# Last stage of a two-layer block with a mixture of experts: expert rows asked for at once, result stored in pieces of 512 tokens

## The chip, the cores and the metric

One core of one Trainium2 chip runs the whole kernel in one launch. The metric is device time in microseconds (us), the median over runs; lower is better.

## What is computed

The input is x, 256 channels by 64 x 64 places, which is 4096 tokens of 256 channels. The reference, cut to what matters here:

```
x = x + attention(layernorm_over_channels(x))        # 8 heads, 4096 x 4096 scores
t = tokens(x)                                        # (4096, 256)
n = layernorm(t)
probs = softmax(n @ router_w.T); top 2 of 8 experts, gates renormalised
t = t + sum over the two chosen e of gate_e * (silu(n @ w1[e].T) * (n @ w3[e].T)) @ w2[e].T
result = t transposed back to (256, 64, 64)
```

The change touches only the last line and the gated sum: `X1 + gate0 * y0 + gate1 * y1`, turned from token rows to channel rows.

## The kernel before

All arrays are float32 except where the kernel splits operands into float16 pairs. The stages run one after another, each in a block of its own in which the five engines have instruction streams of their own, kept together by semaphores; a block ends with all engines meeting.

- Attention (lines 75 to 640) takes about two thirds of the time. It leaves X1, the tokens after the first residual, in on-chip memory: 128 tokens on the partitions, 32 tiles of 256 channels.
- `route` (line 664) normalises, picks two experts per token, and sorts the (token, expert) pairs into 71 tiles of 128 rows. It loads the expert weights WX (line 725, 16 transfers of 682 KB with rows of 2728 bytes) and W2X (lines 732 and 733, rows of 1024 bytes), and stores the normalised tokens to `normed` in DRAM (line 729, 4 transfers of 1024 KB with rows of 1024 bytes). All of these are issued by SyncE (SP).
- `experts` (line 999) runs the 71 tiles. GpSimd (POOL) fetches the rows of a tile and scatters its results with an indirect DMA (line 1024) to `expert_out` in DRAM, so that token s finds its first expert's row at 1 + s and its second's at 1 + 4096 + s. The block ends when the last of these has landed, since the next stage reads `expert_out`.
- `combine` (line 1173) is the stage that changes. It handles NT = 32 tiles of 128 tokens, in NW = 8 chunks of TW = 4 tiles (W = 512 tokens). POOL asks for the rows: for each chunk two transfers of 512 KB (line 1191, rows of 1 KB) into one of NB = 3 buffers of Y, and from the fourth chunk on it waits until VectorE has consumed the chunk three back (line 1189). VectorE (DVE) makes each tile in two `scalar_tensor_tensor` instructions: `fin = Y0 * gate0 + X1` (line 1201) and `fin = Y1 * gate1 + fin` (line 1203), the second after the first has finished. fin has two buffers, given free when TensorE (PE) has read them (line 1200). PE turns the tile in two 128 x 128 transposes into one of two PSUM banks (line 1212), each free when ScalarE (ACT) has copied it (line 1210). ACT copies 128 x 256 elements to fo (line 1221), which has two buffers; it waits until the store that last used the buffer has landed (line 1220). SP stores each tile (line 1227): 128 KB, 256 rows of 512 bytes, a row of a partition's 128 tokens in each of the two channel halves.

The order of the work is written out by hand in these loops; no planner is involved. The buffers' wait lines in the code:

```
1188  if n >= NB:
1189      g.wait_ge(fin_r, (n - NB + 1) * TW)
1199  if t >= 2:
1200      v.wait_ge(o_ps, t - 1)
1209  if t >= 2:
1210      pe.wait_ge(o_cp, t - 1)
1219  if t >= 2:
1220      s.wait_ge(o_out[t % 2], 16 * (t // 2))
```

Of the kernel before, what the change touches and what calls it, by code (L numbers as in the profile page):

```python
# [7 lines left out]
F32, F16, I32 = mybir.dt.float32, mybir.dt.float16, mybir.dt.int32  # L8
ACT = mybir.ActivationFunctionType
ALU = mybir.AluOpType  # L10
X = mybir.AxisListType.X

P = 128
C = 256
S = 4096
NH, D = 8, 32
CK = C // P
HALF = 4
W = 512
NW = S // W  # L20
NT = S // P
TW = W // P
# [618 lines left out]
def phase_c(nc, sb, sem, ps, ident, rwt, X1, st, mv, w1, w2, w3, normed, expert_out, out_v):  # L641

    with ExitStack() as c:
        gate = sb("gate", [P, 2, NT], F32, c)
        source = sb("source", [P, NA], I32, c)
        target = sb("target", [P, NA], I32, c)
        expert = sb("expert", [1, NTS], I32, c)


        with ExitStack() as wts:  # L650
            WX = sb("WX", [P, 2 * E + AHEAD, CK, H], F32, wts)
            WS = WX[:].rearrange("p m k h -> p (m k h)").bitcast(F16).rearrange("p (m a k h) -> p m a k h", a=2, k=CK, h=H)
            unscale = sb("unscale", [P, 1], F32, wts)

            W2X = sb("W2X", [P, 2 * E + 1, HK, C], F32, wts)
            W2S = W2X[:].rearrange("p m k c -> p (m k c)").bitcast(F16).rearrange("p (m a k c) -> p m a k c", a=2, k=HK, c=C)
            hscale = sb("hscale", [P, 1], F32, wts)
            yscale = sb("yscale", [P, 1], F32, wts)
            route(nc, sb, sem, ps, ident, rwt, X1, st, mv, gate, source, target, expert, WX, WS, unscale, W2X, W2S, hscale, yscale, w1, w2, w3, normed)
            experts(nc, sb, sem, ps, ident, source, target, expert, WS, unscale, W2S, hscale, yscale, normed, expert_out)  # L660
        combine(nc, sb, sem, ps, ident, X1, gate, expert_out, out_v)
# [510 lines left out]

def combine(nc, sb, sem, ps, ident, X1, gate, expert_out, out_v):

    NB = 3
    out_of = [expert_out[1 + i * S:1 + (i + 1) * S, :].rearrange("(t p) c -> p t c", p=P) for i in range(2)]
    with ExitStack() as c:
        Y = sb("Y", [P, NB, 2, TW, C], F32, c)
        fin = sb("fin", [P, 2, C], F32, c)
        fo = sb("fo", [P, 2, CK, P], F32, c)  # L1180
        y_in = [sem(f"y_in{b}", c) for b in range(NB)]
        part, fin_r, o_ps, o_cp = [sem("f_" + n, c) for n in ("part", "fin_r", "o_ps", "o_cp")]
        o_out = [sem(f"o_out{b}", c) for b in range(2)]
        with nc.Block() as block:
            @block.gpsimd
            def _(g):
                for n in range(NW):
                    if n >= NB:
                        g.wait_ge(fin_r, (n - NB + 1) * TW)
                    for i in range(2):  # L1190
                        g.dma_start(Y[:, n % NB, i], out_of[i][:, n * TW:(n + 1) * TW]).then_inc(y_in[n % NB], 16)  # L1191

            @block.vector
            def _(v):
                for t in range(NT):
                    n, m = divmod(t, TW)
                    if m == 0:
                        v.wait_ge(y_in[n % NB], 32 * (n // NB + 1))
                    if t >= 2:
                        v.wait_ge(o_ps, t - 1)  # L1200
                    v.scalar_tensor_tensor(fin[:, t % 2], Y[:, n % NB, 0, m], gate[:, 0, t:t + 1], X1[:, t], ALU.mult, ALU.add).then_inc(part, 1)  # L1201
                    v.wait_ge(part, t + 1)
                    v.scalar_tensor_tensor(fin[:, t % 2], Y[:, n % NB, 1, m], gate[:, 1, t:t + 1], fin[:, t % 2], ALU.mult, ALU.add).then_inc(fin_r, 1)  # L1203

            @block.tensor
            def _(pe):
                for t in range(NT):
                    pe.wait_ge(fin_r, t + 1)
                    if t >= 2:
                        pe.wait_ge(o_cp, t - 1)  # L1210
                    for k in range(CK):
                        m = pe.transpose(ps[:, t % 2, k * P:(k + 1) * P], fin[:, t % 2, k * P:(k + 1) * P], ident[:])  # L1212
                    m.then_inc(o_ps, 1)

            @block.scalar
            def _(s):
                for t in range(NT):
                    s.wait_ge(o_ps, t + 1)
                    if t >= 2:
                        s.wait_ge(o_out[t % 2], 16 * (t // 2))  # L1220
                    s.activation(fo[:, t % 2], ps[:, t % 2, 0:C].rearrange("p (k m) -> p k m", k=CK), ACT.Copy).then_inc(o_cp, 1)  # L1221

            @block.sync
            def _(sp):
                for t in range(NT):
                    sp.wait_ge(o_cp, t + 1)
                    sp.dma_start(out_v[:, :, t * P:(t + 1) * P], fo[:, t % 2]).then_inc(o_out[t % 2], 16)  # L1227
                for b in range(2):
                    sp.wait_ge(o_out[b], 16 * (NT // 2))


# [25 lines left out]
```

## Time and profile before

| | us |
|---|---|
| median of 3 runs | 2032.15 (2031.64 to 2032.99) |
| profiled execution, its own time | 2030.63 |
| its span, first to last instruction | 2028.8 |
| last stage, from its first instruction (1964.67) to the end | 64.1 |

The span is what the trace covers; 1.83 us of the profiled execution's time lie around it. Positions such as 1964.67 are microseconds from the span's start. PE, DVE, ACT, POOL and SP are TensorE, VectorE, ScalarE, GpSimd and SyncE; "SPq" and "POOLq" are the issuing queues of SP and POOL; PEclk is the granted clock of TensorE, where 1.00 is 2.4 GHz and 0.50 is 1.2 GHz. "Landing" is the completion of a DMA as the semaphore reports it. DMA share is the mean busy share of the core's 16 DMA engines.

### The profile page before, as it was taken

The numbers are of one execution on the slowest core, as the hardware profiler recorded it, in microseconds if no ns is written. First come the engines' busy times: TensorE is split into PE (matmuls) and PEld (weight loads), VectorE is DVE, ScalarE is ACT, GpSimd is POOL, SyncE is SP. The second block draws the span as 40 slices with busy tenths as digits, with TensorE's granted clock in tenths as the row PEclk, the third lists the DMA queues.
The fourth block names the chain that finished last, engine by engine and source line by source line (L and its number), as shares of the span: only waits on it lengthen the run. The fifth ranks groups of instructions, "written<-read, shape, count | busy, mean of one in ns | idle before, by whom it ended". The sixth has DMA issues, their size and how long they took to land. (4 is left out here: it accounts for less than half of the span.)

```text
span 2028.8 us, 47507 instructions
## 1 busy us (share of the span) xinstructions
PE 1787.3 (88%) x17921; PEld 874.8 (43%) x17922; DVE 1566.7 (77%) x1629; ACT 1255.6 (62%) x1604; POOL 191.9 (9%) x203
## 2 busy tenths in 40 slices
PE   6985999999999999999999999871579999999963
PEld 3443233333333333333333333371457676666741
DVE  6665999999899999998998999976944455445544
ACT  2443899898997998988989989533522222222212
POOL 5001000000000000000000000000013322332221
PEclk8998999999999999999999999855589999999985
DMA  1222000000000000000000000091001111111135
GB/s 52 62 69 55 19 10 10 12 10 10 20 3 20 10 11 12 10 10 17 4 21 10 7 15 10 2 359 55 0 27 41 39 39 41 41 39 39 41 98 174
DMA packets 54851, 77.22 MB, mean 38 GB/s; under 512 B 9120, under 2 KB 39408, under 8 KB 54672
## 3 DMA queue, kind: packets, MB, share of 16 engines
q1 hardware_dynamic: 45120, 47.21, 7.8%
q0 software_dynamic: 9552, 27.54, 4.4%
q8 instruction: 124, 2.03, 0.4%
q14 instruction: 55, 0.45, 0.1%
HBM read 44.04 MB, written 17.69 MB: 30 GB/s over the span
## 5 line engine op out<-in xcount | busy, mean ns | idle before, releaser
L567 ACT ACTIVATE Pb<-ps 128x1024 f32<-128x1024 f32 x1024 | 961.5, 1057 | 118.7 <-PE ps L444 109.3
L624 DVE TENSOR_TENSOR sums<-sums,Pb 128x2048 f32<-128x2048 f32 x432 | 989.3, 2290 | 58.9 <-ACT Pb L567 45.0
L444 PE MATMUL ps<-Q,K 98*32 98x512 f16 x8216 | 542.1, 384 | 52.3 <-ACT Pb L567 34.6
L453 PE MATMUL ps<-Pb,V 128*32 128x512 f32 x4096 | 532.0, 596 | 0.0
L444 PEld LDWEIGHTS ps<-Q,K 98*32 98x32 f16 x8216 | 179.6, 96 | 543.0 <-ACT Pb L567 357.1
L1057 PE MATMUL ps<-WX,xt 128*128 x1704 | 272.1, 309 | 11.0 <-issue 9.1
L1112 ACT ACTIVATE hT<-ps 128x512 f16<-128x512 f32 (+1 forms) x142 | 61.9, 487 | 340.4 <-PE ps L1064 340.4
L1140 DVE TENSOR_TENSOR hT<-ps,hT 128x512 f16<-128x512 f32 (+1 forms) x142 | 72.6, 553 | 192.9 <-ACT hT L1112 192.9
L1057 PEld LDWEIGHTS ps<-WX,xt 128*128 128x128 f16 x1704 | 147.2, 97 | 131.9 <-issue 30.8
L453 PEld LDWEIGHTS ps<-Pb,V 128*32 128x32 f32 x4096 | 124.4, 111 | 105.7 <-issue 1.5
L1074 PE MATMUL ps<-W2X,hT 128*128 x1278 | 151.4, 273 | 1.2 <-ACT hT L1112 1.2
L1074 PEld LDWEIGHTS ps<-W2X,hT 128*128 128x128 f16 x1278 | 124.9, 98 | 15.4 <-issue 1.4
L737 POOL MEMSET W2X<- 128x2048 f32 x1 | 1.8, 1809 | 1121.8 <-POOLq L403 1121.8
L1024 POOL DMA_INDIRECT expert_out<-y,target x71 | 70.1, 987 | 308.4 <-DVE y L1146 308.4
L1134 DVE SCALAR_TENSOR_TENSOR hh<-ps,hscale,sg 128x512 f32<-128x512 f32 (+1 forms) x142 | 74.7, 568 | 17.7 <-ACT sg L1106 10.7
L1019 POOL DMA_INDIRECT xs<-normed,source x72 | 69.9, 971 | 147.2 <-SPq L1026 117.7
L996 PE MATMUL ps<-XH 128*128 128x72 f32 x128 | 36.1, 438 | 45.4 <-DVE XH L919 45.4
L1106 ACT ACTIVATE sg<-ps,unscale 128x512 f32<-128x512 f32 (+1 forms) x142 | 70.1, 555 | 8.7 <-PE ps L1057 8.7
L339 PE MATMUL ps<-xc,wq 128*128 128x512 f32 x128 | 61.8, 629 | 12.2 <-ACT qraw L276 12.2
L461 PE MATMUL ps<-Pb,ones 128*32 128x512 f32 x512 | 65.9, 592 | 0.0
L1212 PE MATMUL ps<-ident,fin 128*128 128x128 f32 x64 | 18.9, 433 | 48.3 <-ACT fo L1221 32.2
L1064 PE MATMUL ps<-ident,hh 128*128 128x128 f32 x426 | 58.1, 273 | 0.0
(210 smaller groups left out, 1294.2 us busy)
## 6 DMA issues: line engine op xcount, KB each, us to landing
WX<-in_w SPq DMA_DIRECT2D x16, 682.0 KB, 10.9
Y<-expert_out POOLq DMA_DIRECT2D x16, 512.0 KB, 5.5
K<-kl SPq DMA_DIRECT2D x96, 64.0 KB, 2.0
Q<-X SPq DMA_DIRECT2D x192, 32.0 KB, 1.8
W2X<-in_w SPq DMA_DIRECT2D x8, 640.0 KB
xin<-in_x SPq DMA_DIRECT2D x8, 512.0 KB, 3.4
xres<-in_x SPq DMA_DIRECT2D x8, 512.0 KB, 3.4
normed<-XH SPq DMA_DIRECT2D x4, 1024.0 KB, 14.8
```

The source lines that it names most:

```text
L444: m = pe.matmul(ps[r * D:(r + 1) * D, score_banks(h) + b], K8[0:KR, f * HALF + j, t * P + r * D:t * P + (r + 1) * D], Q8[0:KR, f, j, :], s ...
L453: m = pe.matmul(ps[j * D:(j + 1) * D, bank(f)], V[:, t, (f * HALF + j) * D:(f * HALF + j + 1) * D], Pb[:, i % NP, j], start=t == 0, stop=t ...
L461: m = pe.matmul(ps[j * D:(j + 1) * D, bank(1 - f)], ones[:, 0:D], Pb[:, i % NP, j], start=t == mine[0], stop=t == mine[-1])
L567: s.activation(Pb[:, i % NP, 2 * a:2 * a + 2], ps[:, at:at + 2], ACT.Exp).then_inc(expd, 1)
L624: v.tensor_tensor(sums[:, f], sums[:, f], Pb[:, i % NP], ALU.add).then_inc(v_sum, 1)
L1019: g.indirect_dma_start(xs[:, i % 2], None, normed[:, :], bass.IndirectOffsetOnAxis(source[:, i:i + 1], 0)).then_inc(x_in[i % 2], 16)
L1024: g.indirect_dma_start(expert_out[:, :], bass.IndirectOffsetOnAxis(target[:, i:i + 1], 0), y[:, i % 2], None).then_inc(y_out[i % 2], 16)
L1057: m = pe.matmul(ps[:, bank + n, 0:b - a], xt[:, px, k], WS[:, bass.ds(2 * e + w, 1), pw, k, a:b].rearrange("p a h -> p (a h)"), start=i == ...
L1074: m = pe.matmul(ps[:, AY, 0:C], hT[:, px, k], W2S[:, bass.ds(2 * e + k // HK, 1), pw, k % HK, :].rearrange("p a c -> p (a c)"), start=n == ...
L1106: m = s.activation(sg[:, a:b], ps[:, A1 + n, 0:b - a], ACT.Silu, scale=unscale[:])
L1134: v.scalar_tensor_tensor(hh[:, a:b], ps[:, A3 + n, 0:b - a], hscale[:], sg[:, a:b], ALU.mult, ALU.mult).then_inc(h_r, 1)
L1140: v.tensor_tensor(hT[:, LO, a:b], ps[:, AT + n, 0:(b - a) * P].rearrange("p (k m) -> p k m", k=b - a), hT[:, HI, a:b], ALU.subtract).then_ ...
```

## The change

All 16 loads of expert rows are issued by SP instead of POOL, at the start of the stage, each chunk into a part of Y of its own and with a semaphore of its own; POOL has no work in the stage. SP then issues 8 stores, one for each chunk of 512 tokens: 512 KB in 256 rows of 2 KB, from a part of fo of its own. ACT copies two tiles at a time, 128 x 512 elements, and waits for no store; it makes 16 copies in place of 32. fin has four buffers and PSUM four banks (two tiles in each). The number, shape and kind of DVE's and PE's instructions stay the same.

```diff
--- before.py
+++ after.py
@@ -1172,61 +1172,55 @@
 
 def combine(nc, sb, sem, ps, ident, X1, gate, expert_out, out_v):
 
-    NB = 3
     out_of = [expert_out[1 + i * S:1 + (i + 1) * S, :].rearrange("(t p) c -> p t c", p=P) for i in range(2)]
+    NF, NO = 4, 4
     with ExitStack() as c:
-        Y = sb("Y", [P, NB, 2, TW, C], F32, c)
-        fin = sb("fin", [P, 2, C], F32, c)
-        fo = sb("fo", [P, 2, CK, P], F32, c)
-        y_in = [sem(f"y_in{b}", c) for b in range(NB)]
-        part, fin_r, o_ps, o_cp = [sem("f_" + n, c) for n in ("part", "fin_r", "o_ps", "o_cp")]
-        o_out = [sem(f"o_out{b}", c) for b in range(2)]
+        Y = sb("Y", [P, NW, 2, TW, C], F32, c)
+        fin = sb("fin", [P, NF, C], F32, c)
+        fo = sb("fo", [P, NW, CK, W], F32, c)
+        y_in = [sem(f"y_in{n}", c) for n in range(NW)]
+        part, fin_r, o_ps, o_cp, o_out = [sem("f_" + n, c) for n in ("part", "fin_r", "o_ps", "o_cp", "o_out")]
         with nc.Block() as block:
-            @block.gpsimd
-            def _(g):
+            @block.sync
+            def _(sp):
                 for n in range(NW):
-                    if n >= NB:
-                        g.wait_ge(fin_r, (n - NB + 1) * TW)
                     for i in range(2):
-                        g.dma_start(Y[:, n % NB, i], out_of[i][:, n * TW:(n + 1) * TW]).then_inc(y_in[n % NB], 16)
+                        sp.dma_start(Y[:, n, i], out_of[i][:, n * TW:(n + 1) * TW]).then_inc(y_in[n], 16)
+                for n in range(NW):
+                    sp.wait_ge(o_cp, (n + 1) * TW // 2)
+                    sp.dma_start(out_v[:, :, n * W:(n + 1) * W], fo[:, n]).then_inc(o_out, 16)
+                sp.wait_ge(o_out, 16 * NW)
 
             @block.vector
             def _(v):
                 for t in range(NT):
                     n, m = divmod(t, TW)
                     if m == 0:
-                        v.wait_ge(y_in[n % NB], 32 * (n // NB + 1))
-                    if t >= 2:
-                        v.wait_ge(o_ps, t - 1)
-                    v.scalar_tensor_tensor(fin[:, t % 2], Y[:, n % NB, 0, m], gate[:, 0, t:t + 1], X1[:, t], ALU.mult, ALU.add).then_inc(part, 1)
+                        v.wait_ge(y_in[n], 32)
+                    if t >= NF:
+                        v.wait_ge(o_ps, t - NF + 1)
+                    v.scalar_tensor_tensor(fin[:, t % NF], Y[:, n, 0, m], gate[:, 0, t:t + 1], X1[:, t], ALU.mult, ALU.add).then_inc(part, 1)
                     v.wait_ge(part, t + 1)
-                    v.scalar_tensor_tensor(fin[:, t % 2], Y[:, n % NB, 1, m], gate[:, 1, t:t + 1], fin[:, t % 2], ALU.mult, ALU.add).then_inc(fin_r, 1)
+                    v.scalar_tensor_tensor(fin[:, t % NF], Y[:, n, 1, m], gate[:, 1, t:t + 1], fin[:, t % NF], ALU.mult, ALU.add).then_inc(fin_r, 1)
 
             @block.tensor
             def _(pe):
                 for t in range(NT):
+                    pair, half = divmod(t, 2)
                     pe.wait_ge(fin_r, t + 1)
-                    if t >= 2:
-                        pe.wait_ge(o_cp, t - 1)
+                    if half == 0 and pair >= NO:
+                        pe.wait_ge(o_cp, pair - NO + 1)
                     for k in range(CK):
-                        m = pe.transpose(ps[:, t % 2, k * P:(k + 1) * P], fin[:, t % 2, k * P:(k + 1) * P], ident[:])
+                        m = pe.transpose(ps[:, pair % NO, half * C + k * P:half * C + (k + 1) * P], fin[:, t % NF, k * P:(k + 1) * P], ident[:])
                     m.then_inc(o_ps, 1)
 
             @block.scalar
             def _(s):
-                for t in range(NT):
-                    s.wait_ge(o_ps, t + 1)
-                    if t >= 2:
-                        s.wait_ge(o_out[t % 2], 16 * (t // 2))
-                    s.activation(fo[:, t % 2], ps[:, t % 2, 0:C].rearrange("p (k m) -> p k m", k=CK), ACT.Copy).then_inc(o_cp, 1)
-
-            @block.sync
-            def _(sp):
-                for t in range(NT):
-                    sp.wait_ge(o_cp, t + 1)
-                    sp.dma_start(out_v[:, :, t * P:(t + 1) * P], fo[:, t % 2]).then_inc(o_out[t % 2], 16)
-                for b in range(2):
-                    sp.wait_ge(o_out[b], 16 * (NT // 2))
+                for pair in range(NT // 2):
+                    n, a = divmod(pair, TW // 2)
+                    s.wait_ge(o_ps, 2 * pair + 2)
+                    s.activation(fo[:, n, :, a * C:(a + 1) * C].rearrange("p k (h m) -> p h k m", h=2),
+                                 ps[:, pair % NO].rearrange("p (h k m) -> p h k m", h=2, k=CK), ACT.Copy).then_inc(o_cp, 1)
 
 
 def kernel(**inputs):
```

## Rows read from the trace of the kernel before

**Rows 1.** Windows, the whole last stage: columns named in the first line.

```profile
core 0: us, PE busy (x) PEld busy (x) DVE busy (x) ACT busy (x) POOL busy (x), PEclk, DMA share, GB/s
...
1965.00:2029.00 64.00, 18.86 (x64) 9.80 (x64) 29.55 (x64) 11.98 (x32) 11.70 (x16) 0.50 0.65 197
```

**Rows 2.** The chain that ended last, stretch 1960 to 2030: start us, us, what.

```profile
by line: DMA result<-fo 65.0%; ACT fo L1221 9.2%; DMA Y<-expert_out 7.9%; issue 3.2%; POOL Y L1191 1.1%; PE ps L1212 1.0%; DVE fin L1201 0.7%; DVE fin L1203 0.7%; ACTq L1220 0.4%; SPq L1227 0.1%; POOLq L1026 0.0%
...
1964.08 0.02 POOLq L1026
...
1964.67 0.81 POOL Y L1191
1965.47 5.52 DMA Y<-expert_out
...
1973.21 4.59 DMA result<-fo
```

**Rows 3.** Waits in the stretch 1938 to 2030: us, times, longest us.

```profile
ACT fo L1221 <- DMA result<-fo: 40.6, 18, 4.9
...
PE ps L1212 <- ACT fo L1221: 32.2, 14, 4.6
...
DVE fin L1201 <- PE ps L1212: 22.0, 14, 3.9
```

**Rows 4.** Timeline, the first tiles of the stage: start us, us, engine.

```profile
1971.02 0.48 DVE L1201 SCALAR_TENSOR_TENSOR fin<-Y,gate,X 128x256 f32<-128x256 f32 x1 [12.71 <-DMA Y<-expert_out]
...
1971.94 0.48 DVE L1201 SCALAR_TENSOR_TENSOR fin<-Y,gate,X 128x256 f32<-128x256 f32 x1
...
1972.08 0.69 PE L1212 MATMUL ps<-ident,fin 128*128 128x128 f32 x2 [14.29 <-DVE fin L1203]
...
1974.71 0.48 DVE L1201 SCALAR_TENSOR_TENSOR fin<-Y,gate,X 128x256 f32<-128x256 f32 x1
```

**Rows 5.** Groups by line and form, stretch 1925 to 2030.

```profile
L1201 DVE SCALAR_TENSOR_TENSOR fin<-Y,gate,X 128x256 f32<-128x256 f32 x32 | 15.4, 482 | 34.7 <-PE ps L1212 22.0 <-DMA Y<-expert_out 12.7
...
L1191 POOL DMA_DIRECT2D Y<-expert_out x16 | 12.0, 762 | 35.3 <-DVE fin L1203 30.2 <-POOLq L1026 5.1
L1221 ACT ACTIVATE fo<-ps 128x256 f32<-128x256 f32 x32 | 12.0, 384 | 59.4 <-DMA result<-fo 40.6 <-PE ps L1212 18.2
...
L1106 ACT ACTIVATE sg<-ps,unscale 128x512 f32<-128x512 f32 x4 | 2.8, 694 | 0.0
```

**Rows 6.** DMA issues of the page: KB each, median us to landing.

```profile
Y<-expert_out POOLq DMA_DIRECT2D x16, 512.0 KB, 5.5
...
xin<-in_x SPq DMA_DIRECT2D x8, 512.0 KB, 3.4
```

**Rows 7.** Tile result: the stores' issue, ns min/median/max, then us to landing.

```profile
L1227 SPq DMA_DIRECT2D result<-fo x32: 372/373/472, 1973.2 to 2026.5; - x32
...
DMA to landing us min/median/max: 1.8/1.9/5.3
```

**Rows 8.** Windows of busy DMA: WX with normed, W2X, Y, the stores.

```profile
1335.00:1340.00 5.00, 5.00 (x28) 5.00 (x27) 0.60 (x2) 1.60 (x5) 0.00 (x0) 0.50 1.05 368
...
1364.00:1366.00 2.00, 0.00 (x0) 0.00 (x0) 2.00 (x2) 0.84 (x1) 0.00 (x0) 0.50 1.11 319
1974.00:1975.00 1.00, 0.77 (x3) 0.37 (x4) 0.96 (x3) 0.11 (x1) 0.00 (x0) 0.50 0.99 336
...
2010.00:2020.00 10.00, 3.34 (x12) 1.83 (x12) 4.67 (x10) 2.63 (x7) 0.00 (x0) 0.50 0.39 120
```

**Rows 9.** Timeline, engine SP, weights asked for ahead.

```profile
1319.96 4.45 SPq L725 DMA_DIRECT2D WX<-in_w  x8
...
1332.44 11.96 SPq L725 DMA_DIRECT2D WX<-in_w  x8
```

**Rows 10.** Tile WX: us from issue to landing.

```profile
DMA to landing us min/median/max: 3.9/10.9/15.3
```

**Rows 11.** Timeline, the last store's ScalarE copy.

```profile
2026.14 0.38 ACT L1221 ACTIVATE fo<-ps 128x256 f32<-128x256 f32 x1 [1.48 <-DMA result<-fo]
```


## The prediction

> **What bounds the kernel now.** The change touches one stage, so I read the windows first: in the 64 us from 1965 on, DVE is busy 29.55 us, PE 18.86, ACT 11.98, and the DMA engines 65% of the time at 197 GB/s [rows 1]. No resource fills the stage, and so something makes them take turns. The chain of waits says what: 65% of the stretch from 1960 is "DMA result<-fo", the landing of a store, against under 2% for DVE's two lines together [rows 2]. The list of waits says who stands still: ACT waits 40.6 us for stores in 18 waits, PE 32.2 us for ACT, DVE 22.0 us for PE [rows 3]. This is one ring: fo has two buffers, ACT may not write one until its last store has landed, PSUM's two banks are not freed meanwhile, then fin's two are not, then Y's three are not, and POOL waits before it asks for the next rows.
>
> A store alone costs 1.8 to 1.9 us to land, but the longest 5.3 [rows 7], and the first one on the chain took 4.59 [rows 2], where loads of Y filled the engines. So the loop pays a latency every two tiles, and more where rows are in flight. DVE's own pace, seen before the ring closes, is 1971.02 to 1971.94 for a tile and 1971.02 to 1974.71 for four: 3.69 us a chunk [rows 4].
>
> **The change, part by part.**
>
> *Stores and buffers.* ACT's 40.6 us of waits for stores go, since no part of fo is used twice. What is late next is DVE: 8 chunks of 3.69 are 29.5 us [rows 4], which agrees with its 29.55 busy [rows 1]. PE's pair of transposes takes 0.69 [rows 4] against a tile's 0.92, so with four buffers of fin it does not hold DVE. ACT's copy doubles in width. There is no 128x512 copy of f32 in this stage; the nearest, of the same width and types and from PSUM, takes 0.69 [rows 5], and two of the old ones are 2 x 0.38 = 0.77 [rows 5]. I take 0.7, once in 1.84 us, hidden under DVE except for the last.
>
> *The first rows.* SP takes over from POOL. Before: the stage opens at 1964.08, POOL's issue begins at 1964.67 and takes 0.81, and the pair lands 5.52 after that, at 1970.99 [rows 2]. For SP: a 512 KB transfer takes 3.4 us from issue to landing [rows 6], the fastest 682 KB one 3.9 [rows 10]. At 368 GB/s [rows 8] their data are 1.4 and 1.9, which leaves 2.0 fixed in both. For the rate of Y's 1 KB rows on SP's queue the nearest row is W2X, loads with rows of the same size on the same queue: 319 GB/s; the other end is 368, with larger rows in the mix; POOL's own loads ran at 336 [rows 8]. With 319 the first pair (1.05 MB) needs 3.3, so it lands 5.3 after 1964.1: 1969.4. The bounds are 1969.0 (368 GB/s) and 1971.0 (no better than POOL).
>
> The Trainium skill (DMA: Bandwidth & Descriptors, Latency and other measured facts) gives a first byte after about 0.6 us on the hardware path of SP and about 1 us on GpSimd's. By that alone the first pair would gain 0.4 and not 1.6, and the sum below would be 1.2 later; no row here shows SP and POOL asking for the same bytes.
>
> *All other loads.* 8.39 MB at 319 GB/s are 26.3 us, a chunk each 3.29, less than DVE's 3.69: DVE waits for rows once. The point from which DMA binds DVE is 1.05 MB in 3.69 us, or 284 GB/s. DVE's instructions took the same 0.48 at 336 GB/s of traffic as with little of it [rows 4, 5, 8], so I add nothing for traffic in on-chip memory. POOL's 16 issues (12.0 us [rows 5]) vanish; none was on the chain but the first.
>
> *SP's queue.* Each issue is 0.37 [rows 7] while there is room. There will not be: when weights were asked for ahead, eight issues took 4.45 us and a later eight 11.96 [rows 9], as SP stood before a full queue. So SP will be held at Y's loads for most of their 26 us, and behind them stand its wait for ACT and the first stores, the first of which is ready at 1969.4 + 3.69 + 0.75 + 0.7 = 1974.5. Stores therefore run after the loads. Nobody waits for them but the end, so this costs nothing unless the queue is then still full. Check: the last rows land at 1964.1 + 2.0 + 26.3 = 1992.4. The stores, 4.19 MB at 368 GB/s, need 11.4: 2003.8.
>
> *The tail.* DVE ends at 1969.4 + 29.5 = 1998.9. PE adds 0.75 with the handover, ACT 0.7: 2000.4. The last store, 512 KB: the ends are 1.9 (it costs what 128 KB costs [rows 7]) and 7.5 (four of those, by size). I take 3.4, the row of the same size and the same 2 KB rows, though a load [rows 6]: 2003.8. This is the same moment as the queue's sum, so two limits meet. Behind the landing come 0.4: the last copy began at 2026.14 and took 0.38 [rows 11], its store 1.9 [rows 7], so it landed at 2028.4, and the span was 2028.8.
>
> *Sum.* The span goes from 2028.8 to 2004.2, by 24.6. Against the profiled execution's own 2030.63 (1.83 around the span) that is 2006.0. The median is 1.52 above that execution, so the forecast is 2032.15 - 24.6 = 2007.6.
>
> **The rivals.**
>
> *The queue binds.* Loads and stores now share one queue and run one after the other, 12.58 MB in all. Before, the engines showed 120 GB/s at a share of 0.39 during the stores, so 308 GB/s when busy [rows 8]. If loads and stores both reach only 300, the last store lands at 1966.1 + 41.9 = 2008.0; with 0.4, 1.83 and 1.52 the time is 2011.8. For it: the two sums tie, 319 is near 284, and loads of 1 KB rows were at a share of 1.11 already. Against it: 368 with loads and stores mixed.
>
> *One transfer after another.* If "all at once" is not what SP's queue does, and each load pays its whole 3.4 us, 16 of them need 54.4 and the last pair lands at 2018.5. Behind it come a chunk (3.69), PE, ACT, the store and the end (0.75, 0.7, 3.4, 0.4): 2027.4, time 2030.8, no change. Against it: eight issues in 4.45 us [rows 9] with 368 GB/s in a window behind them [rows 8]; a queue without overlap at 3.4 us for 512 KB would show 154.
>
> *Slower: the long stores are slow.* If a store's time goes by bytes, 1.9 us for 128 KB is 7.5 for 512 KB. Standing behind the loads, eight need 60 us from 1992.4: they end at 2052.4, and the time is 2056.2. It decides from 36.0 / 8 = 4.5 us a store on, as the stores before were done at 2028.4. For it: no row shows a 2 KB-row store to result, and its rows lie 16 KB apart. Against it: loads of in_x have the same layout and land in 3.4 [rows 6], and most of a lone store's 1.9 is latency, since the engines are busy only 39% of the time in the stretch of stores [rows 8].
>
> The Trainium skill (the same page and section) lists copies in HBM whose rows lie a large power of two apart as slow, 207 GB/s at 512 KiB and 103 at 4 MiB. At 103 the stores would need 41 us and the kernel would be slower by some 5; but its smallest distance is far above these 16 KB (only the two channel halves lie 2 MB apart), and no run here shows such a fall.
>
> **How the numbers follow.** DVE-bound forecast 0.72; the queue binds 0.21; one after another 0.03; long stores slow 0.04. The lower end takes loads at 368 (-0.4), a last store of 1.9 (-1.5) and 0.7 for the spread of a median: 2005.0. The upper end takes the binding queue (+4.2) and the first pair at 1971.0 (+1.6): 2013.4. What lies outside, the last two cases and a little of the first two, is about 0.15. A measurement of this kernel can tell about 0.2%, 4 us, from no change: faster 0.93, same 0.03, slower 0.04.
>
> **What the changed profile would show.** Right: no wait of ACT for result; DVE's L1201 line idle once, about 5.3 us, for Y, and its busy time still 29.5 us in one unbroken stretch that ends near 1999; a DMA share near 1 from 1966 to 2002, near 320 GB/s until 1992; stores issued only after some 1985; the last landing near 2004. Wrong: DVE waiting for Y between chunks (loads under 284 GB/s), a last store that waits over 2 us longer than 3.4 (the queue binds), a first pair after 1971 (SP is no faster than POOL), a stage before 1964 that has moved, or DVE instructions over 0.48 us.

## The result and the profile after

| | us |
|---|---|
| before, median of 4 runs | 2032.57 (2031.64 to 2033.20) |
| changed, median of 4 runs | 2010.64 (2006.64 to 2011.93) |
| ratio | 0.9888, 95% interval 0.9873 to 0.9902 |
| profiled execution of the changed kernel, its own time and span | 2010.25 and 2008.5 |

The change makes the kernel 1.1% faster, 20 to 26 us by the interval. The forecast was 2007.6. In two later comparisons of the same kernel the ratio was 0.9886 (0.9869 to 0.9902) and 0.9868 (0.9850 to 0.9886).

Now the views of before, for the changed kernel. The list of waits, stretch 1940 to 2010 (us, times, longest us):

```profile
ACT fo L1222 <- PE ps L1214: 35.9, 16, 17.3
...
DVE fin L1202 <- DMA Y<-expert_out: 11.5, 1, 11.5
```

ACT no longer waits for a store at all; what stood in [rows 3] as three links of one ring is gone. DVE waits for rows once; of the 11.5 us, 5.7 lie behind the opening of this stage at 1968.8 and the rest is the end of the stage before. The groups by line and form in the last stage show the work that is left:

```profile
L1204 DVE SCALAR_TENSOR_TENSOR fin<-Y,gate,fin 128x256 f32<-128x256 f32 x32 | 15.5, 485 | 1.1
L1202 DVE SCALAR_TENSOR_TENSOR fin<-Y,gate,X 128x256 f32<-128x256 f32 x32 | 15.3, 479 | 11.5 <-DMA Y<-expert_out 11.5
L1222 ACT ACTIVATE fo<-ps 128x512 f32<-128x512 f32 x16 | 9.6, 598 | 35.9 <-PE ps L1214 35.9
```

DVE's instructions last as long as before [rows 5]; ACT's wide copy takes 0.60 where I had taken 0.7. The chain that ended last, stretch 1955 to 2010 (start us, us, what):

```profile
by line: DVE fin L1202 24.9%; DVE fin L1204 22.5%; DMA Y<-expert_out 9.4%; issue 6.4%; PE ps L1214 1.3%; ACT fo L1222 1.1%; SPq L1188 0.7%
...
1968.87 0.37 SPq L1188
...
1969.29 5.18 DMA Y<-expert_out
...
1974.49 0.50 DVE fin L1202
...
2003.43 0.50 DVE fin L1204
...
2003.97 0.70 PE ps L1214 x2
2004.69 0.60 ACT fo L1222
```

From 1974.49 to 2003.9 the chain is DVE's two lines, tile for tile, where it had been stores landing [rows 2]. Ahead of it stand one issue and one pair of loads, behind it one pair of transposes, one copy and one store. SP's timeline, and the windows of the loads (1975 to 1990) and of the stores (1996 to 2002):

```profile
1968.87 19.34 SPq L1188 DMA_DIRECT2D Y<-expert_out  x16
1988.26 17.43 SPq L1191 DMA_DIRECT2D result<-fo  x8
```

```profile
core 0: us, PE busy (x) PEld busy (x) DVE busy (x) ACT busy (x) POOL busy (x), PEclk, DMA share, GB/s
1975.00:1990.00 15.00, 11.01 (x32) 4.62 (x32) 14.42 (x33) 4.18 (x7) 0.00 (x0) 0.50 1.09 349
1996.00:2002.00 6.00, 4.54 (x14) 1.74 (x13) 5.75 (x15) 1.92 (x4) 0.00 (x0) 0.50 1.05 408
```

SP stands before a full queue: 16 issues take 19.34 us, and no store is issued before 1988.26, although the first was ready at about 1979.6. Loads of 1 KB rows move at 349 GB/s, stores of 2 KB rows at 408. The tile result (issue in ns min/median/max, then us to landing):

```profile
L1191 SPq DMA_DIRECT2D result<-fo x8: 372/518/1327, 1988.3 to 2005.3; - x8
...
DMA to landing us min/median/max: 2.7/8.2/9.2
```

The median store lands 8.2 us after its issue, behind loads and other stores, and nobody waits for it; the last, alone in the queue, takes 2.7.

### The profile page after: what moved, and what is told of

Read it like the earlier page. It is cut to its first block and busy times, and to the rows that moved or that the text cites. A ratio compares the mean times of both kernels' runs of the same rounds, so it can differ in the third digit from the quotient of the medians.

```text
span 2008.5 us, 47418 instructions
## 1 busy us (share of the span) xinstructions
PE 1793.3 (89%) x17921; PEld 874.9 (44%) x17922; DVE 1565.4 (78%) x1629; ACT 1253.2 (62%) x1588; POOL 179.9 (9%) x187
## 5 line engine op out<-in xcount | busy, mean ns | idle before, releaser
L1057 PE MATMUL ps<-WX,xt 128*128 x1704 | 272.1, 309 | 10.8 <-issue 8.8
L1134 DVE SCALAR_TENSOR_TENSOR hh<-ps,hscale,sg 128x512 f32<-128x512 f32 (+1 forms) x142 | 74.7, 568 | 17.8 <-ACT sg L1106 10.8
L996 PE MATMUL ps<-XH 128*128 128x72 f32 x128 | 36.1, 438 | 45.4 <-DVE XH L919 45.4
L339 PE MATMUL ps<-xc,wq 128*128 128x512 f32 x128 | 62.0, 630 | 10.9 <-ACT qraw L276 10.8
L1146 DVE TENSOR_SCALAR y<-ps,yscale 128x256 f32<-128x256 f32 x71 | 34.3, 483 | 23.9 <-PE ps L1074 23.9
```

What stands on the lines that cost most here:

```text
L1057: m = pe.matmul(ps[:, bank + n, 0:b - a], xt[:, px, k], WS[:, bass.ds(2 * e + w, 1), pw, k, a:b].rearrange("p a h -> p (a h)"), start=i == ...
L1134: v.scalar_tensor_tensor(hh[:, a:b], ps[:, A3 + n, 0:b - a], hscale[:], sg[:, a:b], ALU.mult, ALU.mult).then_inc(h_r, 1)
```

## The experiments

All figures of "last stage" below run from the moment it opens (0.05 us ahead of SP's first issue, 0.58 ahead of POOL's) to the end of the span: 64.7 us before, 39.7 changed. The diffs are cut to the lines that carry the edit, and `...` stands for what is left out of a line.

### Where the stage opens, and TensorE's clock

The last stage of the changed kernel opened at 1968.8, 4.7 us later than before, though no instruction ahead of it was changed. Three profiles of unchanged kernels look at that. No diff.

> The kernel before, unchanged, profiled again. Theory (the 4.7 us that the changed kernel's last stage started later come from TensorE's clock in the first stage and not from the change): this profile has the last stage opening anywhere between 1964 and 1970, in step with the time that TensorE's clock is at 0.50 in the first 160 us, and a last stage of 64.7 us within 0.5. Rival (the change moves the earlier stages): the last stage opens at 1964.1 within 0.5 again.

> The changed kernel, unchanged, for the interval and a second profile. Theory (TensorE's clock early in the kernel differs between executions): the last stage is 39.7 us within 0.3, the time lies between 2006 and 2012, and the moment at which the last stage opens moves with the time that the clock is at 0.50 in the first 160 us. Rival: it opens at 1968.8 within 0.5 again.

> The changed kernel, unchanged, beside the two others on the same chip. Theory: a last stage of 39.6 us within 0.3, as in the two profiles so far, and an opening of the stage that depends on where TensorE's clock is at 0.50 before 1960. Rival: a last stage that varies by over 0.5.

Kernel before again: opens at 1963.7, last stage 64.6. Changed kernel again: 1967.4 and 39.4, then 1966.4 and 39.6. The last stage repeats within 0.3 us and its opening moves by over 2 between profiles of the changed kernel. Windows of the first stage in three profiles (us; busy PE, PEld, DVE, ACT, POOL; granted clock; DMA share; GB/s), each followed by the DVE timeline's last centring of x, which marks how far the stage has come. Before:

```profile
17.00:31.00 14.00, 13.53 (x29) 7.67 (x30) 14.00 (x1) 3.83 (x7) 14.00 (x1) 0.53 0.06 23
42.00:53.00 11.00, 9.12 (x39) 4.57 (x37) 9.59 (x12) 3.07 (x7) 0.00 (x0) 1.00 0.04 15
76.00:80.00 4.00, 4.00 (x20) 1.99 (x19) 1.29 (x2) 2.19 (x4) 0.00 (x0) 1.00 0.40 90
```

```profile
157.09 1.28 DVE L190 TENSOR_TENSOR xc<-xin,ps 128x512 f32<-128x512 f32 x2 [2.48 <-PE ps L307]
```

Changed, the first profile:

```profile
17.00:31.00 14.00, 13.23 (x39) 6.86 (x40) 14.00 (x1) 7.22 (x12) 14.00 (x1) 1.00 0.07 27
42.00:53.00 11.00, 11.00 (x32) 6.09 (x31) 6.66 (x8) 1.40 (x4) 0.00 (x0) 0.54 0.02 6
76.00:80.00 4.00, 4.00 (x7) 1.66 (x6) 1.76 (x4) 2.26 (x4) 0.00 (x0) 0.57 0.07 16
```

```profile
161.91 1.29 DVE L190 TENSOR_TENSOR xc<-xin,ps 128x512 f32<-128x512 f32 x2 [2.48 <-PE ps L307]
```

Changed, the third:

```profile
17.00:31.00 14.00, 13.50 (x29) 7.67 (x30) 14.00 (x1) 3.80 (x6) 14.00 (x1) 0.53 0.07 26
42.00:53.00 11.00, 9.12 (x39) 4.56 (x37) 9.59 (x12) 3.08 (x7) 0.00 (x0) 1.00 0.05 20
76.00:80.00 4.00, 4.00 (x20) 1.98 (x19) 1.28 (x2) 2.19 (x4) 0.00 (x0) 1.00 0.40 88
```

```profile
157.07 1.28 DVE L190 TENSOR_TENSOR xc<-xin,ps 128x512 f32<-128x512 f32 x2 [2.47 <-PE ps L307]
```

The clock falls for some time in every case. Where it is low from 17 to 31, the stage reaches 157.1. Where it is low from 42 to 53 and again from 76 to 80, PE is busy all 11 us of the first window, at 0.54, with 32 matmuls where it ran 39 in 9.12 us at full clock, and 7 in the second where it ran 20; the stage reaches 161.9, 4.8 us later. The third profile of the changed kernel has the low clock in the same place as the kernel before, and the same 157.07. So the late opening of the first profile is not the change's doing: it is where the low clock fell in that execution. I had expected the sum of time at the low clock to decide, but between these it is the place: the changed kernel's first profile and its third have the same sum there, 13.7 us, and the second, with the low clock only between 37 and 45 and half that sum, reaches 158.2. The place is not the whole account either: in `stores_only` the clock is low from 15 to 29 and again from 46 to 50, and that stage reaches 157.1. What puts it in one place or the other stays open.

From that last centring to the opening of the last stage the kernel before takes 1807.0 us (1806.7 in its second profile) and the changed kernel 1806.9 in its first, so all of the 4.7 us lies in the first stage. The second and third profiles of the changed kernel take 1809.2 and 1809.3 there. That is the 2.3 us by which the third still opened later than before (1966.4 against 1964.1). It also differs between executions of one and the same changed kernel, and its cause stays open. `before_again` opened at 1963.7, 0.4 us earlier than the first profile: that is the rival's forecast and just below the theory's 1964, so it does not help the theory. Against the rival speak the three profiles of the changed kernel, which open at 1968.8, 1967.4 and 1966.4, and `fo_two` below, which differs from it in the buffers of fo alone and opens at 1963.7. The kernel before spreads as well: the spans of 13 executions compared with `stores_only` go from 2026.5 to 2034.2.

### Only the stores' half

```diff
-        Y = sb("Y", [P, NW, 2, TW, C], F32, c)
+        Y = sb("Y", [P, NB, 2, TW, C], F32, c)     # NB = 3
-                        sp.dma_start(Y[:, n, i], out_of[i]...).then_inc(y_in[n], 16)
+                    if n >= NB:
+                        g.wait_ge(fin_r, (n - NB + 1) * TW)
+                        g.dma_start(Y[:, n % NB, i], out_of[i]...).then_inc(y_in[n % NB], 16)
```

(Against the changed kernel: the loads are as before.)

> Only the half of the change behind VectorE: four buffers of fin, four PSUM banks, ACT's copies of 128x512, fo never reused, 8 stores of 512 KB. The loads stay with POOL in three buffers, as before. Theory (the gain is the ring through the stores, and DVE's pace is what is left): nearly all of the gain, a last stage of 41 to 43 us against 64.7 before and 39.7 changed, DVE waiting for Y once for about 7 us and little later. Rival (asking for all rows at once gives the gain): over 50 us, with DVE waiting for Y between chunks.

Measured: ratio 0.9896 (0.9879 to 0.9912), last stage 44.2 us. That is 20.5 of the 25.0 us, far under the rival's 50, though above my 43. DVE's timeline at its waits for Y:

```profile
1972.75 0.48 DVE L1207 SCALAR_TENSOR_TENSOR fin<-Y,gate,X 128x256 f32<-128x256 f32 x1 [12.84 <-DMA Y<-expert_out]
...
1992.84 0.48 DVE L1207 SCALAR_TENSOR_TENSOR fin<-Y,gate,X 128x256 f32<-128x256 f32 x1 [1.60 <-DMA Y<-expert_out]
```

The first rows come 7.1 us after the opening, and DVE waits for them again in the middle, 2.5 us in all with the smaller waits. I read this as stores and loads sharing the engines from two queues: a load lands after 6.9 us (median), and it is asked for only when its buffer is free. This half holds several edits at once. No run makes only fo larger, so what the deeper fin and PSUM and the wider copies have in the 20.5 us is not told apart.

### Only the loads' half

```diff
-            @block.gpsimd        # with its wait for a free buffer
+                for n in range(NW):
+                    for i in range(2):
+                        sp.dma_start(Y[:, n, i], out_of[i]...).then_inc(y_in[n], 16)
                 for t in range(NT):
                     sp.wait_ge(o_cp, t + 1)
```

(Against the kernel before, with Y of eight chunks.)

> Only the other half: all 16 loads issued by SP at the start into a Y that is never reused; fin, PSUM, ACT's copies, fo's two buffers and the 32 stores of 128 KB as before, the stores behind the loads in SP's queue. Theory: no gain, as the ring through the stores stays, and the first store is only issued some 19 us into the stage and lands after the last load, about 27 us in; then 15 pairs of tiles at 2.35 us, 35 us: a last stage of 62 to 66 us against 64.7 before. Rival (asking for all rows at once gives the gain): under 55 us.

Measured: ratio 1.0002 (0.9992 to 1.0012), last stage 65.0 us. Its waits in the last stage:

```profile
ACT fo L1213 <- DMA result<-fo: 41.3, 16, 18.5
...
PE ps L1204 <- ACT fo L1213: 34.8, 15, 17.6
DVE fin L1193 <- PE ps L1204: 23.4, 14, 17.2
```

This is the ring of [rows 3] again, 41.3 us against 40.6, with one wait of 18.5 at its head: the first stores are held behind the loads. The sum is the theory's 62 to 66 us, but "no gain" is two large terms that cancel. ACT's copy of the third tile, which waits for the first store to land, in the kernel before and then here, followed by the next pair:

```profile
1977.89 0.72 ACT L1221 ACTIVATE fo<-ps 128x256 f32<-128x256 f32 x2 [3.78 <-DMA result<-fo]
```

```profile
1991.55 0.71 ACT L1213 ACTIVATE fo<-ps 128x256 f32<-128x256 f32 x2 [18.48 <-DMA result<-fo]
1993.90 0.87 ACT L1213 ACTIVATE fo<-ps 128x256 f32<-128x256 f32 x2 [1.65 <-DMA result<-fo]
```

It begins 27.2 us after the opening instead of 13.8, so 13.4 us are lost at the head. From there to the copy of the last tile the ring takes 35.1 us instead of 48.3 (2026.14 in [rows 11], 2026.61 here), so 13.2 are won, because no loads are in flight any more and a pair of tiles passes in 2.35 us. So asking for all rows at once, ahead of the stores in one queue, is worth nothing while the stores' buffers are reused. What it is worth with the rows on a queue of their own and fo reused, no run shows. Beside the other half of the change it is worth the remaining 4.5 us.

### Loads at once, but from POOL

```diff
-            @block.sync
+            @block.gpsimd
                 for n in range(NW):
                     for i in range(2):
-                        sp.dma_start(Y[:, n, i], ...)
+                        g.dma_start(Y[:, n, i], ...)
```

> The changed kernel with its 16 loads issued by POOL in place of SP, still all at once and into a Y never reused. Loads and stores are then on two queues. Theory (SP's single queue keeps the stores from taking bandwidth from loads): the first pair lands 1.5 us later; from the fifth chunk on stores go beside loads and DVE waits for Y for 1 to 4 us in all; a last stage of 41 to 45 us against 39.7. Rival (the issuing engine does not matter, and DVE's pace hides all): 41.2 us, all of it from the first pair.

Measured: ratio 0.9888 (0.9871 to 0.9904), last stage 41.7 us. DVE's waits for Y:

```profile
1976.56 0.48 DVE L1205 SCALAR_TENSOR_TENSOR fin<-Y,gate,X 128x256 f32<-128x256 f32 x1 [12.41 <-DMA Y<-expert_out]
...
2002.96 0.48 DVE L1205 SCALAR_TENSOR_TENSOR fin<-Y,gate,X 128x256 f32<-128x256 f32 x1 [0.64 <-DMA Y<-expert_out]
```

The first pair lands 6.6 us after the opening against 5.6 with SP, and then DVE waits once more, 0.64 us. Between the theory's 1 to 4 us and the rival's none it is nearly the rival, and the last stage of 41.7 us is in the theory's range and 0.5 above the rival's 41.2. The loads did lose bandwidth to the stores: the last chunk comes 33.0 us after the opening, where in `dve_half` below, with the loads ahead of all stores, it comes after 26.6. But DVE's own pace needs it hardly earlier. The engine that issues is worth 1.0 us at the head and 2.0 in all in these single profiles, which the ratio does not resolve.

### Small stores, never reused

```diff
-        fo = sb("fo", [P, NW, CK, W], F32, c)
+        fo = sb("fo", [P, NT, CK, P], F32, c)
-                    sp.dma_start(out_v[:, :, n * W:(n + 1) * W], fo[:, n])      # 8 of them
+                    sp.dma_start(out_v[:, :, t * P:(t + 1) * P], fo[:, t])      # 32 of them
```

> The changed kernel with 32 stores of 128 KB (rows of 512 bytes) in place of 8 of 512 KB, fo still never reused and ACT's copies still of 128x512. Theory (with no reuse the size counts only through the queue): 32 issues at 0.37 us are 11.9 us, rows of 512 bytes move at 300 to 330 GB/s in place of 408, so the stores need 13 us behind the loads and the queue empties 0.5 to 3 us after DVE is done; with a last store of 1.9 and not 2.7 us the last stage is 39.5 to 43 us. Rival (the longer pieces are what gives the gain): over 50 us.

Measured: ratio 0.9891 (0.9874 to 0.9907), last stage 42.2 us. A window of the stores:

```profile
2001.00:2007.00 6.00, 2.06 (x6) 0.86 (x6) 1.91 (x5) 1.20 (x2) 0.00 (x0) 0.50 0.83 238
```

The stores' issues, and their landing:

```profile
L1191 SPq DMA_DIRECT2D result<-fo x32: 468/504/1477, 1987.4 to 2007.9; - x32
...
DMA to landing us min/median/max: 2.0/2.3/7.4
```

DVE ends as early as in the changed kernel, 34.9 us after the opening against 35.1, but the stores run at 238 GB/s, under my 300: the last of them is issued at 2007.9, 3.5 us after the last copy (2004.4), where it follows the copy at once in the changed kernel. What holds them is SP and not the DMA engines. An issue takes 0.50 us (median) and not the 0.37 that I had expected, 14 of them follow each other from 2000.9 to 2007.9, every 0.54 us, and 128 KB in 0.54 us are 243 GB/s. Meanwhile each lands after 2.0 to 2.3 us and the engines are at 0.83, so no store stands behind a full queue there. So the long pieces are worth 2.5 us, through the number of issues; the larger part of the 25.0 needs none of them.

The Trainium skill (DMA: Bandwidth & Descriptors, Specifications) puts the least transfer for line rate at 512 bytes. No run here can show it, as none keeps the engines full with rows of 512 bytes. An estimate from the busy share, 238 / 0.83 = 287 GB/s against 408 / 1.05 = 389 for rows of 2 KB, speaks for a lower rate at 512 bytes.

### Two large buffers of fo

```diff
-        fo = sb("fo", [P, NW, CK, W], F32, c)
+        fo = sb("fo", [P, 2, CK, W], F32, c)
+                    if a == 0 and n >= 2:
+                        s.wait_ge(o_out[n % 2], 16 * (n // 2))
```

> The changed kernel with two buffers of fo (of 512 tokens each), so that ACT waits from the third chunk on for the store of two chunks before. Theory (the stores stand behind the loads in one queue, and only an fo that is never reused hides that): ACT waits for the first store until 27 us into the stage, some 14 us; six more chunks of 3.7 follow less what is buffered: a last stage of 50 to 55 us against 39.7. Rival (two large buffers are enough, as a store of 512 KB lands in about 3 us and a chunk takes DVE 3.7): 40 us.

Measured: ratio 0.9912 (0.9896 to 0.9929), last stage 45.4 us. Its waits:

```profile
ACT fo L1226 <- DMA result<-fo: 17.7, 5, 13.6
...
PE ps L1216 <- ACT fo L1226: 7.7, 1, 7.7
DVE fin L1204 <- PE ps L1216: 5.5, 1, 5.5
```

The wait that I expected is there: ACT's longest for a store is 13.6 us, as the store of the first chunk stands behind all loads. But of that only 5.5 reach DVE. I had not counted what lies between: four pairs of tiles in PSUM and four tiles in fin are 12 tiles, 11 us of DVE's pace. So the mechanism is right and its price was 5.7 us and not 10 to 15.

### A finer head and tail

```diff
+                for m in range(TW):
+                    for i in range(2):
+                        sp.dma_start(Y[:, 0, i, m:m + 1], out_of[i][:, m:m + 1]).then_inc(y_first[m], 16)
```

(and the last chunk stored in two pieces)

> The changed kernel with its first chunk asked for in four pieces of one tile (128 KB for each of the two experts) and its last chunk stored in two pieces of 256 tokens. Theory (DVE's 29.5 us set the end, between the first landing and the last store): DVE starts 2 to 3 us earlier, the last store is 0.5 us shorter; the queue is then nearly the limit, so the last stage is 37.0 to 38.5 us against 39.7. Rival (the queue already binds): no less than 39.5.

Measured: ratio 0.9887 (0.9869 to 0.9905), last stage 40.1 us, no gain. SP's and DVE's timelines:

```profile
1964.95 3.67 SPq L1189 DMA_DIRECT2D Y<-expert_out  x8
1968.98 8.12 SPq L1192 DMA_DIRECT2D Y<-expert_out  x8
```

```profile
1967.70 0.49 DVE L1211 SCALAR_TENSOR_TENSOR fin<-Y,gate,X 128x256 f32<-128x256 f32 x1 [8.61 <-DMA Y<-expert_out]
...
1970.07 0.48 DVE L1211 SCALAR_TENSOR_TENSOR fin<-Y,gate,X 128x256 f32<-128x256 f32 x1 [0.32 <-DMA Y<-expert_out]
...
1975.28 0.48 DVE L1211 SCALAR_TENSOR_TENSOR fin<-Y,gate,X 128x256 f32<-128x256 f32 x1 [3.29 <-DMA Y<-expert_out]
```

DVE does start 2.9 us earlier relative to the opening, and then stands 3.29 us for the second chunk: SP spends 3.67 us on eight small issues, 0.46 each for 128 KB, so the queue is not filled (the engines' share is 0.82 from 1967 to 1969 and 0.77 from 1969 to 1971), and the next chunk comes that much later. The rival's number is right and its reason is not: the loss is at the head, not in a full queue.

### Pieces of two tiles

```diff
+                for q in range(NT // 2):
+                    n, m = divmod(2 * q, TW)
+                    for i in range(2):
+                        sp.dma_start(Y[:, n, i, m:m + 2], out_of[i][:, 2 * q:2 * q + 2]).then_inc(y_in[q], 16)
```

(and the last chunk stored in two pieces)

> The changed kernel with its rows asked for in 32 loads of 256 KB (two tiles of one expert each) and with the last chunk stored in two pieces of 256 tokens. Theory (DVE starts with the first landing and must then find each next piece in time; pieces of 256 KB still fill the queue, those of 128 KB did not): two issues take 0.8 us and the pieces' data 1.5, against DVE's 1.84; DVE starts 1.2 to 1.7 us earlier and does not wait again, the last store is 0.2 to 0.5 us shorter: a last stage of 37.7 to 38.6 us against 39.6. Rival (smaller pieces lose in the queue what they win at the head, as pieces of 128 KB did): 39.3 us or more.

Measured: ratio 0.9871 (0.9849 to 0.9893), last stage 39.0 us; the changed kernel beside it 0.9868. DVE started 3.5 us after the opening, waited 0.64 more, and was done 1.5 us earlier, but the end came only 0.6 earlier. Windows (columns as above):

```profile
2000.00:2002.00 2.00, 0.69 (x2) 0.29 (x2) 0.03 (x1) 0.60 (x1) 0.00 (x0) 0.50 0.97 368
2002.00:2004.00 2.00, 0.00 (x0) 0.00 (x0) 0.00 (x0) 0.00 (x0) 0.00 (x0) 0.50 0.53 189
```

At 2001.4, when the last copy is done, the engines are still at 0.97 with stores that stood behind the loads. Neither theory nor rival had that number. The 0.6 us of the profile are far below what the comparison resolves, so there is no faster version to offer.

### How far the queue's own limit is

```diff
-                    v.scalar_tensor_tensor(fin[:, t % NF], Y[:, n, 0, m], ...).then_inc(part, 1)
-                    v.wait_ge(part, t + 1)
-                    v.scalar_tensor_tensor(fin[:, t % NF], Y[:, n, 1, m], gate[:, 1, t:t + 1], fin[:, t % NF], ...)
+                    v.scalar_tensor_tensor(fin[:, t % NF], Y[:, n, 0, m], ...).then_inc(fin_r, 1)
```

(The kernel leaves out the second expert's share of the result.)

> The changed kernel without DVE's second instruction of each tile: the second expert's rows are loaded but not multiplied by their gate and not added, and all else stays. It shows how near the DMA queue's limit stands behind DVE's. Theory (both limits nearly tie): DVE waits for Y between chunks, the loads' last rows land 26.4 us after the stage opens, the stores' 4.19 MB at 408 GB/s follow without a gap, 10.3 us, and the last stage is 36.8 to 38.0 us against 39.6. Rival (DVE is far the greater limit): 30 to 34 us; rival (DVE is no limit): 39.6.

Measured: ratio 0.9875 (0.9856 to 0.9894), last stage 37.1 us. DVE's timeline, first, second and last chunk:

```profile
1973.84 1.67 DVE L1202 SCALAR_TENSOR_TENSOR fin<-Y,gate,X 128x256 f32<-128x256 f32 x4 [11.29 <-DMA Y<-expert_out]
1976.84 1.67 DVE L1202 SCALAR_TENSOR_TENSOR fin<-Y,gate,X 128x256 f32<-128x256 f32 x4 [1.33 <-DMA Y<-expert_out]
...
1994.92 1.67 DVE L1202 SCALAR_TENSOR_TENSOR fin<-Y,gate,X 128x256 f32<-128x256 f32 x4 [1.29 <-DMA Y<-expert_out]
```

Chunks now come at the pace of the loads: 1973.84 to 1994.92 for seven, 3.01 us each, in place of DVE's 3.67. The stage is 2.6 us shorter, and with these pieces a faster DVE could give no more. Its clock in the first stage fell as in the changed kernel's first profile (0.54 from 42 to 53), and that stage came to 161.86.

## Why the prediction was right, and where its terms were off

The steps of the prediction, in its order, against the first profile of the changed kernel:

| step | predicted | measured |
|---|---|---|
| opening of the stage | 1964.1 | 1968.8 |
| first pair of loads after it | 5.3 | 5.6 |
| DVE, 32 tiles | 29.5 | 29.4 (1974.49 to 2003.92) |
| PE, ACT and handovers | 1.5 | 1.4 |
| last store to landing | 3.4 | 2.7 |
| last stage | 40.1 | 39.7 |
| rate of loads, of stores | 319, 368 GB/s | 349, 408 |

- **The ring through the stores was what bound the stage.** Shown by both halves alone: `loads_only` keeps the ring and gains nothing, `stores_only` removes it and gains 20.5 of 25.0 us. Which of its buffers gives how much is not shown, and the nothing of `loads_only` is 13.4 us lost at the head against 13.2 won in the ring.
- **DVE's pace is what comes next.** Shown by the chain and by `dve_half`, where taking DVE's work away shortens the stage, but by 2.6 us only.
- **The step that missed is the opening.** I took 1964.1 as given, since nothing ahead of the stage changes, and listed a stage before 1964 that has moved among the signs of being wrong. It was 4.7 us later in that execution, through TensorE's clock in the first stage. A saving of 25.0 us in the stage became 20.4 between the two profiled executions. The forecast time of 2007.6 was 3.0 under the first median, inside the range. That it was not further off is partly chance: the median stands 0.4 above the profiled execution, where I took 1.5 from the kernel before. The later comparisons lie on both sides of it as far as a ratio tells: 24.6 us are a ratio of 0.9879.
- **"Two limits meet" was wrong by size.** The queue's sum was to end with DVE's, 40.1 us into the stage. `dve_half` puts it at 37.1, because both rates were sized from rows too low: 349 and 408 GB/s make 24.0 + 10.3 us in place of 26.3 + 11.4. So the rival that the queue binds, given 0.21, was further off than I thought. In variants the way to the DMA engines does bind: SP's issues in `small_pieces`, and the backlog of stores in `pairs`.
- **SP's queue.** That SP would be held for most of the loads, with the stores behind, came as described (19.34 us), and that it costs nothing holds only for an fo that is never reused: `fo_two` pays 5.7 us.
- **SP against POOL.** Rows gave 1.6 us for the first pair, the latencies of the Trainium skill 0.4. `pool_loads` says 1.0 (6.6 against 5.6), between the two.
- **The other rivals.** One transfer after another: refuted, 349 GB/s. Slow long stores: refuted, 2.7 us for 512 KB, under the 4.5 from which it would have decided. Stores ran at 408 GB/s with rows 16 KB apart, so the slow rates that the Trainium skill (DMA: Bandwidth & Descriptors, Latency and other measured facts) lists for far larger distances did not show here.

## What to carry to other kernels

When no engine fills a stage and the list of waits closes into a ring, find the link whose latency is not work (here a store that had to land), and give that one buffers; the other half of the change, asking for loads early, was worth nothing without it as tried here, ahead of the stores in their queue. Loads issued all at once hold back every later transfer of their queue, so what stands behind them must be something that nobody waits for. Before you shorten a piece at the head, check that the issuing queue can still fill the engines with pieces of that size.

## What the runs showed of the hardware

- The place of TensorE's low clock early in the kernel differs between executions of the same program: 17 to 31 us in one, 42 to 53 and 76 to 80 in another, about the same sum, and the second ends the stage 4.8 us later.
- Stores with rows of 2 KB ran at 408 GB/s and loads with rows of 1 KB at 349, both on SP's queue. Stores of 128 KB with rows of 512 bytes ran at 238, held by SP's issues, one every 0.54 us.
- SP issued 16 loads of 512 KB in 19.34 us, about the pace of their data, and a store that was ready 10.8 us into the stage was issued at 19.4.
- One 512 KB store alone in the queue lands in 2.7 us, where 128 KB took 1.8 to 1.9 in the kernel before [rows 7].
